# Layer 2 in four row tiles, and another split of layer 1 between VectorE and ScalarE, in a three-layer feature-crossing kernel

**Profile.** How to read it: one execution, slowest core, us unless ns; L and a number is a source line. 1 busy time by engine, 2 the same in 40 slices (tenths; PEclk the granted TensorE clock), 3 DMA queues, 4 the chain that set the end, 5 groups by cost and what they waited for, 6 DMA issues and landing times.

```text
span 1354.8 us, 22347 instructions
## 1 busy us (share of the span) xinstructions
PE 1259.2 (93%) x5973; PEld 1017.0 (75%) x5973; DVE 1154.3 (85%) x3647; ACT 812.0 (60%) x2493; POOL 979.8 (72%) x954
## 2 busy tenths in 40 slices
PE   0399999799999999999999999999999999999987
PEld 0266777578877788777877788777887888788876
DVE  4299999699799997999889897999889998899870
ACT  3155766467466755667566665667556674666542
POOL 7788688677778777886877867886878865465540
PEclk9999999899999999999999999999999999999998
DMA  8322022211222032211222122320322112210101
GB/s 252 82 80 74 17 75 69 72 42 34 75 84 65 15 78 63 80 52 22 75 74 74 29 42 76 83 65 13 78 66 74 49 27 74 80 62 27 31 0 16
DMA packets 101820, 82.78 MB, mean 61 GB/s; under 512 B 45497, under 2 KB 72123, under 8 KB 101617
## 3 DMA queue, kind: packets, MB, share of 16 engines
q1 hardware_dynamic: 90447, 76.23, 19.5%
q0 software_dynamic: 9984, 2.58, 2.5%
q10 hardware_dynamic: 1264, 2.56, 0.6%
HBM read 65.36 MB, written 10.69 MB: 56 GB/s over the span
## 4 chain that ended last, share of the span: by engine, by line
PE 76%; DVE 10%; DMA 4%; issue 3%; POOL 3%; SPq 3%; ACT 1%; DVEq 0%; POOLq 0%
PE u_ps L525 51%; PE x_ps L500 9%; DVE parts L834 6%; PE post_ps L551 5%; PE post_ps L543 4%; POOL xg L430 3%; PE post_ps L560 2%; DVE z_ps L752 2%; DVE z_lo L743 1%; DMA x_rows<-xp 1%; PE post_ps L568 1%; SPq L368 1%; DMA xt_rows<-xt 1%; SPq L363 1%; DMA x2r<-x 1%
## 5 line engine op out<-in xcount | busy, mean ns | idle before, releaser
L834 DVE SCALAR_TENSOR_TENSOR parts<-u_ps,xp,parts 128x128 f32<-128x128 f32 x2816 | 773.6, 340 | 70.4 <-PE u_ps L525 64.7
L310 POOL TENSOR_TENSOR parts<-parts 128x1024 f32<-128x1024 f32 x508 | 621.6, 1224 | 229.4 <-DVE parts L834 131.0
L724 ACT ACTIVATE parts<-u_ps,xp 128x128 f32<-128x128 f32 x1920 | 551.7, 371 | 344.1 <-PE u_ps L525 337.2
L525 PE MATMUL u_ps<-w_hi,x_hi 128*128 128x512 f32 (+1 forms) x1280 | 553.0, 432 | 20.8 <-DVE parts L834 18.1
L525 PE MATMUL u_ps<-w_lo,x_hi 128*128 128x512 f32 (+1 forms) x1280 | 496.4, 388 | 0.0
L525 PE MATMUL u_ps<-w_hi,x_lo 128*128 128x512 f32 (+1 forms) x1280 | 496.3, 388 | 0.0
L430 POOL DMA_INDIRECT xg<-tbl,ids_all x312 | 296.4, 950 | 93.7 <-issue 72.7
L525 PEld LDWEIGHTS u_ps<-w_hi,x_hi 128*128 128x128 f32 x1280 | 241.7, 189 | 110.5 <-DVE parts L834 61.4
L525 PEld LDWEIGHTS u_ps<-w_hi,x_lo 128*128 128x128 f32 x1280 | 240.9, 188 | 48.8
L525 PEld LDWEIGHTS u_ps<-w_lo,x_hi 128*128 128x128 f32 x1280 | 242.5, 189 | 42.3 <-issue 0.2
L658 ACT ACTIVATE z_hi<-z_ps 117x512 fp32r<-117x512 f32 (+1 forms) x217 | 130.9, 603 | 107.8 <-DVE z_ps L752 104.6
(11 more groups left out here) (69 smaller groups left out, 592.5 us busy)
## 6 DMA issues: line engine op xcount, KB each, us to landing
x_rot<-xt_rows SPq DMA_DIRECT2D x186, 234.0 KB
x2r<-x SPq DMA_DIRECT2D x256, 32.0 KB
xg<-tbl,ids_all POOLq DMA_INDIRECT x312
xt_rows<-xt SPq DMA_DIRECT2D x31, 156.0 KB
x_rot<-xt_rows SPq DMA_DIRECT2D x31, 156.0 KB
w_twice<-L_rec_f SPq DMA_DIRECT2D x4, 760.5 KB
x_rows<-xp SPq DMA_DIRECT2D x8, 320.0 KB, 13.2
blk<-x_rows SPq DMA_DIRECT2D x128, 20.0 KB
```

The source lines that it names most:

```text
L310: eng.tensor_tensor(s[:, to:to + count], s[:, to:to + count], s[:, of:of + count], ALU.add).then_inc(add_step, 1)
L525: last = pe.matmul(out, x1[:, q % 2, r * P:(r + 1) * P], w[:, cols], start=(k == 0), stop=(k == 2))
L724: act.activation(parts[:, i % 2, features_of(True, i, u) + k, :], u_ps[s % RING][:, k * M:(k + 1) * M], ACT.Copy, scale=xp[:, j % 2, i, f: ...
L834: dve.scalar_tensor_tensor(acc, prod, x0, acc, ALU.mult, ALU.add).then_inc(dve_part, 1)
```

**Timings so far.**

| what | value |
|---|---|
| time, median of 3 runs | 1355.34 us (1355.29 to 1355.71) |
| the profiled execution's own time | 1356.59 us |
| its span in the profile | 1354.8 us |
| one group, from the dense transpose of one to that of the next (713.6 to 872.8) | 159.2 us |
| TensorE busy, in the 160 us from 745 to 905 / from 905 to 1065 | 156.51 / 159.03 us |
| VectorE busy, same stretches | 143.94 / 146.03 us |
| ScalarE busy, same stretches | 100.94 / 103.44 us |
| GpSimd busy, same stretches | 126.63 / 126.62 us |
| VectorE, multiply and add of a feature | x2816, 773.6 us |
| DMA engines' share of the time, same stretches | 0.22 / 0.23 |

**Task.**

```python
e = jnp.stack([tbl_f[ids[:, f]] for f in range(39)], axis=1)     # 1024 x 39 x 16
xk = e
for W in (f0, f1, f2):       # (39*39, 128), (128*39, 128), (128*39, 128)
    z = jnp.einsum('bfd,bgd->bfgd', e, xk).reshape(b, f * g, d)
    xk = jnp.einsum('bpd,pm->bmd', z, W)
    outs.append(xk)
z = jnp.sum(jnp.concatenate(outs, axis=1), axis=-1)              # 1024 x 384
h = jnp.maximum(jnp.concatenate([z, dense_ctx], axis=1) @ W_top1 + b_top1, 0.0)
h = jnp.maximum(h @ W_top2 + b_top2, 0.0)
y = h @ W_top3
```

**Change tried.** Layer 2's 16 products of 128 rows and 320 columns become 64 of 32 rows (two samples by 16 dimensions) and 80 columns. The four row tiles of a step go to four PSUM banks. They are issued in three bursts per group (6, 6 and 4 steps), and four copies empty the banks after each burst; in steady state the banks are one taken from the ring of layer 1, `post_ps`, `a_ps` and `z_ps`. After the last group VectorE makes half of the copies. `x2` goes to HBM in five pieces and comes back in three transfers, where 32 transfers from SBUF to SBUF regrouped it. The rotated copies of `x0` are read from SBUF by 39 rows each (20 transfers per quarter), without the way through HBM. ScalarE takes banks 1, 3, 5, 7 and 9 in odd tiles. Several slots of the schedule move.

```diff
-ACT_BANKS = ((1, 4, 6, 9), (1, 4, 6, 9))
+ACT_BANKS = ((1, 4, 6, 9), (1, 3, 5, 7, 9))
+ROWS = 32
+RT = P // ROWS
+PAIR = BLK // RT
+BURSTS = ((0, 6), (6, 12), (12, 16))
+PIECES = ((0, 4), (4, 8), (8, 12), (12, 15), (15, 16))
...
-A_AT = -10
+A_AT = -7
-Z1_AT = [5 + 3 * c for c in range(CHUNKS)]
+Z1_AT = [3 + 3 * c for c in range(CHUNKS)]
...
-P2_SLOT = [27 + 4 * t for t in range(NBLK)]
-S2_SLOT, S2_PER_SLOT = 114, 2
+P2_SLOT = (28, 68, 108)
+S2_SLOT, S2_PER_SLOT = 116, 2
...
+PIECE_SLOT = (54, 94, 134, SLOTS + 3, SLOTS + 11)
...
-        blk = sb("blk", [P, NBLK, BLK * FX])
+        blk = sb("blk", [P, NBLK, PAIR * FX])
...
+        def burst_banks(g, w, s):
+            if g < GROUPS - 1:
+                return u_bank(g + 1, s, w), post_ps, a_ps, z_ps
+            return (post_ps, a_ps, z_ps, x1_ps) if w % 2 else tuple(u_ps)
...
             def rotate(n, c):
-                sp.wait_ge(xt_rows_in[n % 2], 16 * ((n + 1) // 2))
+                sp.wait_ge(xt_copied, n + 1)
                 if n > 1:
                     sp.wait_ge(z_ready, CHUNKS * (n - 1) + c + 1)
-                rows = xt_rows[n % (2 * QUADS)]
-                stretches = bass.AP(tensor=rows.tensor, offset=rows.offset + RPC * c * COLS,
-                                    ap=[[COLS, slabs_of(c)], [COLS, F], [1, COLS]])
-                sp.dma_start(x_rot[0:rows_of(c), c, :], stretches).then_inc(rot_in[c], 16)
+                for k in range(slabs_of(c)):
+                    r = RPC * c + k
+                    sp.dma_start(x_rot[F * k:F * (k + 1), c, :], xt[r:r + F, n % 2, :]).then_inc(rot_in[c], 16)
-            def regroup(half, arrived):
-                rows = BLK * HALF
-                for t in range(NBLK):
-                    sp.dma_start(x2r[half * rows:(half + 1) * rows, t, :],
-                                 x2[BLK * t:BLK * (t + 1), half * HALF:(half + 1) * HALF, :]
-                                 ).then_inc(arrived[t * len(arrived) // NBLK], 16)
+            def send_x2(g, k):
+                first, end = PIECES[k]
+                sp.wait_ge(x2_ready, g * TILES + end)
+                for arrived in x2r_in:
+                    reach(sp, arrived, 16 * (g - 1))
+                sp.dma_start(x2_rows[g % 2, :, first:end, :], x2[:, first:end, :]).then_inc(x2_out[k], 16)
+            def fetch_x2(g):
+                for k in range(len(PIECES)):
+                    sp.wait_ge(x2_out[k], 16 * (g + 1))
+                rows = x2_rows[g % 2].rearrange("(t b) d m -> (b d) t m", b=BLK)
+                for w, (t, end) in enumerate(BURSTS):
+                    reach(sp, p2_ready, len(BURSTS) * (g - 1) + w + 1)
+                    sp.dma_start(x2r[:, t:end, :], rows[:, t:end, :]).then_inc(x2r_in[w], 16)
...
                 if s in P2_SLOT:
-                    t = P2_SLOT.index(s)
...
-                    pe.matmul(banks[t % len(banks)][:, 0:BLK * FX], x2r[:, t, :], blk[:, t, :],
-                              start=True, stop=True).then_inc(p2_ready, 1)
+                    w = P2_SLOT.index(s)
+                    pe.wait_ge(x2r_in[w], 16 * (g + 1))
+                    pe.wait_ge(blk_in, BLK * 16 * (g + 1))
+                    pe.wait_ge(dt_copied, g + 1)
+                    if g < GROUPS - 1:
+                        bank_is_free(pe, g + 1, s, w)
+                        pe.wait_ge(z_lo_ready, CHUNKS * (QUADS * (g + 1) + w + 1))
+                        pe.wait_ge(xt_copied, min(QUADS * (g + 2) + (-1, 0, 2)[w], ALL_QUADS))
+                        reach(pe, p2_copied, RT * (len(BURSTS) * g + w))
...
+                    t, end = BURSTS[w]
+                    for k in range(end - t):
+                        for r, bank in enumerate(burst_banks(g, w, s)):
+                            rows = slice(ROWS * r, ROWS * (r + 1))
+                            last = pe.matmul(bank[:, PAIR * FX * k:PAIR * FX * (k + 1)], x2r[rows, t + k, :], blk[rows, t + k, :],
+                                             start=True, stop=True)
+                    last.then_inc(p2_ready, 1)
...
-                for t in range(NBLK):
-                    if s == P2_SLOT[t] + 1:
-                        act.wait_ge(p2_ready, NBLK * g + t + 1)
-                        act.activation(p2[:, :, BLK * t:BLK * (t + 1)],
-                                       banks[t % len(banks)][:, 0:BLK * FX].rearrange("p (b f) -> p f b", f=FX),
-                                       ACT.Copy).then_inc(p2_copied, 1)
+                for w, slot in enumerate(P2_SLOT):
+                    for r, bank in enumerate(burst_banks(g, w, slot)):
+                        if s == slot + 1 + r and (g < GROUPS - 1 or r % 2 == 0):
+                            act.wait_ge(p2_ready, len(BURSTS) * g + w + 1)
+                            copy_pairs(lambda out, x: act.activation(out, x, ACT.Copy), w, r, bank).then_inc(p2_copied, 1)
```

More of the change, by code:

```diff
@@ L27 @@
 SLOTS = TILES * BANKS
-ACT_BANKS = ((1, 4, 6, 9), (1, 4, 6, 9))
+ACT_BANKS = ((1, 4, 6, 9), (1, 3, 5, 7, 9))
 BLK = 8
 NBLK = P // BLK
-NARR = 8
+ROWS = 32
[3 more added lines that the diff above has]
+PIECES = ((0, 4), (4, 8), (8, 12), (12, 15), (15, 16))
 XR_ACT, XR_DVE = (2, 4, 6), (0, 1, 3, 5)
@@ L35 @@
 ALL_QUADS = GROUPS * QUADS
-HALF = D // 2
 XW = RPC * F + 1
@@ L90 @@
 XP_SLOT = [82 + 4 * q for q in range(QUADS)]
-XP_T_SLOT = (93, 99, 158, SLOTS + 2)
+XP_T_SLOT = (93, 103, 158, SLOTS + 36)
 XT_AFTER = 2
-LAST_HALF_SLOT, Y_SLOT, DENSE_SLOT, HALF_SLOT, BLOCKS_SLOT = 11, 15, 16, 96, 112
+Y_SLOT, DENSE_SLOT, BLOCKS_SLOT = 15, 16, 114
+PIECE_SLOT = (54, 94, 134, SLOTS + 3, SLOTS + 11)
 GATHER_LAST, GATHER_FROM = 7, 10
@@ L165, in build @@
         w0_twice = nc.dram_tensor("w0_twice", (2, F, 2 * F, M), FP32).ap()
-        xt_rows = nc.dram_tensor("xt_rows", (2 * QUADS, 2 * F, COLS), FP32).ap()
+        x2_rows = nc.dram_tensor("x2_rows", (2, P, D, M), FP32).ap()
         x0_rows = nc.dram_tensor("x0_rows", (P, D, FX), FP32).ap()
@@ L187, in build @@
         rot_in = [sem(f"rot_in{c}") for c in range(CHUNKS)]
-        x2r_in0 = [sem("x2r_in0")]
-        x2r_in1 = [sem(f"x2r_in1_{n}") for n in range(NARR)]
+        x2_out = [sem(f"x2_out{k}") for k in range(len(PIECES))]
+        x2r_in = [sem(f"x2r_in{w}") for w in range(len(BURSTS))]
         y_out = sem("y_out")
@@ L200, in build @@
         xp0_ready = sem("xp0_ready")
-        xt_rows_in = [sem(f"xt_rows_in{k}") for k in range(2)]
         xr_act = sem("xr_act")
@@ L223, in build @@
         p2_copied = sem("p2_copied")
+        p2_copied_dve = sem("p2_copied_dve")
         s2_ready = sem("s2_ready")
@@ L235, in build, with u_bank, bank_is_free, copy_pairs @@
         first_banks = (*u_ps, z_ps)
+        ring = []
+        for abs_slot in range(GROUPS * SLOTS):
+            ring.append((abs_slot, None))
+            if abs_slot >= SLOTS and abs_slot % SLOTS in P2_SLOT:
+                ring.append((abs_slot, P2_SLOT.index(abs_slot % SLOTS)))
+        place = {user: k for k, user in enumerate(ring)}
+        def u_bank(j, s, w=None):
+            return u_ps[place[j * SLOTS + s, w] % RING]
+        def bank_is_free(pe, j, s, w=None):
+            k = place[j * SLOTS + s, w] - RING
+            if k < 0:
+                return
+            slot, pw = ring[k]
+            pj, (pi, pu) = slot // SLOTS, divmod(slot % SLOTS, BANKS)
+            if pw is not None:
+                pe.wait_ge(p2_copied, RT * (len(BURSTS) * (pj - 1) + pw) + 1)
+            elif pu in ACT_BANKS[pi % 2]:
+                pe.wait_ge(act_part, pj * NA + features_before(True, pi, pu + 1))
+            else:
+                pe.wait_ge(dve_part, pj * ND + features_before(False, pi, pu + 1))
+        def burst_banks(g, w, s):
+            if g < GROUPS - 1:
+                return u_bank(g + 1, s, w), post_ps, a_ps, z_ps
+            return (post_ps, a_ps, z_ps, x1_ps) if w % 2 else tuple(u_ps)
+        def copy_pairs(copy, w, r, bank):
+            t, end = BURSTS[w]
+            n = (end - t) * PAIR * FX
+            return copy(p2[:, :, BLK * t:BLK * end].rearrange("g f (t b) -> g t b f", b=BLK)[:, :, PAIR * r:PAIR * (r + 1), :],
+                        bank[:, 0:n].rearrange("g (t b f) -> g t b f", b=PAIR, f=FX))
         block = ctx.enter_context(nc.Block())
@@ L271, in rotations_due @@
                 g, q = divmod(n, QUADS)
-                rows_out = (g - 1) * SLOTS + XP_T_SLOT[q] + XT_AFTER + 1
+                in_xt = (g - 1) * SLOTS + XP_T_SLOT[q] + XT_AFTER + 1
                 for c in range(CHUNKS):
                     product = (n - 2) * QSLOTS + (Z1_AT if n == 2 else Z_AT)[c]
-                    if j * SLOTS + s == max(rows_out, product + 1):
+                    if j * SLOTS + s == max(in_xt, product + 1):
                         yield n, c
@@ L312, in add_up @@
             eng.wait_ge(add_step, done + len(steps))
[L313 to L317, removed]
+            for k, (first, end) in enumerate(PIECES):
+                if i == first:
+                    reach(eng, x2_out[k], 16 * j)
```

(72 more changed lines are left out.)

**Predicted.** TensorE was taken to set the pace, VectorE next. Seven groups at 6.8 us less give 47 us; with 3 us more and 5 us less at the end, 1 us less at the start and 4 us for borrowed banks: 1310 us, range 1292 to 1335.

**Outcome.** Slower: a run takes 1.9% more time than it did.

The changed kernel takes 1381.39 us (median of 4 runs, 1379.02 to 1383.38) against 1355.53 us: 1.0189 times as long, with a 95% interval of 1.0176 to 1.0201. It is slower by 26 us; 1310 us was predicted.

What follows compares the result with a forecast made beforehand.

Steps and rivals of the forecast that it cites:

- GpSimd sums 19 terms instead of 15 in every second tile: GpSimd's additions in every second tile: some 10 us more on 127 per group, close to its limit, not over.
- 0.55 us for a product, 8.8 us for the 16 of a group: Layer 2's products on TensorE: present cost, from a layer-1 bank with a product behind it against one alone.
- I estimate 0.25 us per step: Layer 2's four row tiles side by side on TensorE: 4 us left, 4.8 us less per group.
- I take 4 us off the total for the banks that a burst borrows.: Layer 2's bursts on TensorE: an allowance of 4 us in the whole kernel for borrowed banks.
- VectorE's relief, 2 us per group: 32 of 384 feature products go to ScalarE, 9 us off VectorE per group; TensorE's waits shrink by 2 us.
- The way of `x2`: At the end, a store now precedes the fetch, which was one transfer of 2.25 us: some 3 us more.
- The 159.2 us per group: Time of a group of 128 samples from group 1 on, with TensorE busy for nearly all of it.
- The end and the start: End: 3 us more for the store, 5 us less for the bursts; start: about 1 us less.
- The strongest way to the other side: Bursts wait in TensorE's queue for data or banks, 3 us or more each, GpSimd late: 1370 us; slower 0.06.

Runs made afterwards that it cites:

- the old split: Changed kernel with ScalarE back on banks 1, 4, 6 and 9 in every tile, the rest of the change kept: 1362.05 us.
- the longer sums: Kernel before with one more GpSimd addition of 4 x 128 columns in odd tiles, into sums already spent: 1380.75 us.

**Why the prediction was wrong.**

The main cause: GpSimd became the engine that sets the pace. ScalarE's fifth bank gives it four more terms to add in every odd tile. In the 13 of 16 tiles in which it also issues three gathers, it needs 10.66 us for an odd tile and 9.29 for an even one, back to back, on average 9.97 us, while the kernel before went at 9.74 us per tile. The backlog reaches VectorE through the two buffers of the parts (waits for GpSimd: 4.1 us before, 44.9 us after) and TensorE through VectorE. GpSimd's work for tiles 0 to 6 comes to an estimated 69.1 us, where the changed kernel with most gathers left out takes 64.7, and the difference comes out as longer tiles 6 and 7. The group went from 155.8 to about 160 us. The runs that show it: in the kernel before, one more addition of 1.4 us on GpSimd in odd tiles, and nothing else, gave 1380.75 us; in the changed kernel, two thirds of the gathers left out gave 1330.07 us, while the same took only 6 us off the kernel before (1349.27 us); the changed kernel with the old split gave 1362.05 us, so 19 of the 26 us go with the split. The rest stands mainly in tiles 10 to 13, in which TensorE limits and into which the third burst came. That is read from the trace and not shown by a run.

Point by point:

- **"GpSimd sums 19 terms instead of 15 in every second tile, some 10 us more on 127: close to its limit, not over."** This is the step that failed. The extra time was sized rightly (6.50 us for the five additions against 5.12 for four, in 8 tiles of a group: 11 us). The limit was taken wrongly: from busy time, averaged over 160 us. The gaps of 0.30 us between gathers are not counted as busy but are GpSimd's own time, and the tiles without gathers give slack that two buffers can't carry to the others. The price of a tile, read from start to start, was in the old trace: 9.31 us of 9.74, and by it an estimated 65.2 us of the 66.0 that tiles 0 to 6 took. The Trainium skill, "GPSIMD Engine Reference", section 3.1 (Elementwise), gives 4497 ns for an addition of 2048 fp32 elements on this engine. Half of it, 2.25 us, is an estimate for 1024. This trace has 2.42 us, 8% more.
- **"0.55 us for a product, 8.8 us for the 16 of a group"**, all of it on TensorE's path. The price was right and the place wrong. With the products in the kernel before cut to 8 of their 320 columns, some 5.2 us of TensorE's work per group went, about as much as the 4.8 us that the forecast took off, and the group fell by only 2.1 us. Seven of the 16 lay in tiles in which VectorE is idle for 0.10 us only (of these tiles only tile 5 became shorter, by 0.44 us), and of what the others freed VectorE took part back.
- **"I estimate 0.25 us per step"**, with four row tiles side by side. Right: 0.23 us. The bursts are cheap, but they stand at three points, the third of them in a stretch that TensorE limits and that had no product before; its slot went from 0.68 to 1.83 us. With the old split the rest of the change made the group 2.6 us longer, 158.4 us, and the kernel 0.5% slower.
- **"I take 4 us off the total for the banks that a burst borrows."** ScalarE's copies of 480 elements from the borrowed banks took 1.04 to 1.16 us each where one of 320 had taken 0.45, but with the old split cutting them short gave 2.5 us of 1362, and 0.15 us per group, so they are not the cause. The Trainium skill, "TensorEngine Tiling (Array Packing)", section PSUM Bottleneck, warns that the copies may become the limit behind faster products; here they held tiles 3 and 7 by 1.06 us each, and VectorE held the next tiles by as much without them.
- **VectorE's relief, 2 us per group** by the forecast, is real: VectorE's busy time fell by 32 us. What it is worth shows in the last group, in which no gathers are issued. From its first bank to its last it took 149.4 us before, 151.7 us with the change but the old split, 148.5 us with the new split too. So the new split alone gave 3.2 us where GpSimd was free, and the rest of the change cost 2.3 us. In the groups with gathers it could not show behind GpSimd.
- **The way of `x2`**, which the forecast counted only at the end, gave something at the start. In group 1 of the kernel before TensorE waited 9.3 us for the first regrouping transfers (169.6 us for the group, against 161.5 in the changed kernel with the old split). This hides in the totals. With two thirds of the gathers left out of both kernels the changed one was 19 us faster (1330.07 against 1349.27 us), but 7.7 us of that lie in group 0, 11.9 us in group 1, and 0.3 us in each steady group.
- **The 159.2 us per group** was one longer group, behind a gather that began 6.07 us late; the others from the third on took 155.8 us. This made the slack of every other engine look larger by 2%, and it showed already that a delay of GpSimd reaches the pace.
- **The end and the start**: 3 us more for the store, 5 us less for the bursts and 1 us less at the start were forecast. The end took 3.0 us more (39.2 to 42.2 us after layer 1's last bank). From the last bank to the last `x2` tile it took 0.6 us more. The way through HBM cost 2.1 us (3.1 to 5.2 us from that tile to the first product) and the bursts with their copies gave 2.3 us back. But the 39 products with the weights took 11.65 us instead of 8.99, at a granted clock of 0.76 instead of 1.00. The first bank of layer 1 began 0.5 us earlier.

The strongest way to the other side was named as bursts that wait, "with GpSimd late in the odd tiles", at 1370 us: GpSimd was the half of it that counted most.

What stays open: the stretch with the first burst grew by 1.2 us with the old split, and how that divides into TensorE's own 1.5 us and the refill of the ring behind it was not tried apart. The third burst was not tried in another place. The new split was not tried in the kernel before as it stands; the longer sums stand in for its GpSimd part alone. Why the one gather began late is not known.

**What to carry to other kernels.**

An engine off the chain has a limit per tile, not per kernel: read its cost of one tile from start to start in the fullest stretch, gaps included, and compare it with the pace there before giving it more. Here a share of 72% hid a slack of 4% in the tiles with gathers (9.31 of 9.74 us). And before pricing work that is taken off the busiest engine, look in each stretch which engine has no idle time; only what stands in the stretches that the busiest engine limits is gained, and moving it into one big block can put it where it costs in full.

**What the runs showed of the hardware.**

- Four products of 32 rows, in four row tiles and four banks, start within 0.02 us, and a following quartet 0.11 us later; with 128 columns of weights and 80 of data a two-instruction `float32` product of each tile costs 0.23 us for all four together. A product of 128 rows and 320 columns cost 0.55 us.
- ScalarE's copies out of those banks took 1.04 to 1.16 us for 128 x 480 elements and 0.76 to 0.88 us for 128 x 320, where 128 x 320 had taken 0.45 us before. What in the new order of the elements costs this was not taken apart.
- The granted clock fell also inside a run, not only at the end. Windows of the changed kernel, tiles 6 to 8 of one group (columns as above):

```profile
924.62:936.30 11.68, 10.86 (x88) 8.60 (x88) 9.53 (x32) 5.75 (x19) 10.52 (x10) 1.00 0.23 68
936.30:947.98 11.68, 9.00 (x32) 6.13 (x30) 9.48 (x23) 9.41 (x25) 9.93 (x12) 0.87 0.03 2
947.98:957.93 9.95, 9.95 (x38) 7.94 (x37) 8.25 (x26) 7.06 (x20) 6.63 (x6) 0.81 0.07 27
```

TensorE was busy for 9.00 of 11.68 us while VectorE waited for GpSimd, with no gap longer than 2.01 us, and in the next tile, though busy throughout, it had 0.81; that tile took 9.95 us against a median of 9.38. In two other groups the same tile had 0.93 and 0.89 and took 9.15 and 9.20 us, no more than at 1.00 (9.38). So the wait came back as a lower clock in this tile in three groups, and cost time there in one.
